# The second pass's division joins the projection stage, and three loads are issued a stage earlier

**Trace summary.** One profiled execution on the slowest core, in us unless ns is written; L12 is line 12 of the kernel. 1 busy time (PEld: TensorE's weight loads), 2 busy tenths in 40 slices (PEclk: granted clock), 3 DMA queues, 4 the chain that ended last, 5 costly groups with the idle time before them and its releaser, 6 DMA issues. The chain is left out here.

```text
span 4258.6 us, 62841 instructions
## 1 busy us (share of the span) xinstructions
PE 2838.8 (67%) x19910; PEld 2522.2 (59%) x19911; DVE 2954.4 (69%) x7062; ACT 1294.5 (30%) x1568; POOL 2649.5 (62%) x2665
## 2 busy tenths in 40 slices
PE   3677677767645566666558466666666657997688
PEld 2666566666645555555556355555565547886566
DVE  4767777776765666666656577777778777996545
ACT  2323223232334444444441122223222223444100
POOL 3777777777557777777770677777777723554000
PEclk7666565666666767777779677777777768998799
DMA  3222222222135555555551333333333314451453
GB/s 74 60 62 62 61 62 59 62 61 62 44 95 141 145 135 135 133 143 144 141 148 30 90 104 104 104 104 104 103 105 104 105 46 104 113 118 44 155 148 87
DMA packets 163300, 415.60 MB, mean 98 GB/s; under 512 B 61300, under 2 KB 88272, under 8 KB 156841
## 3 DMA queue, kind: packets, MB, share of 16 engines
q0 software_dynamic: 95296, 224.30, 20.3%
q1 hardware_dynamic: 64404, 187.52, 16.9%
q10 hardware_dynamic: 3432, 1.61, 0.1%
HBM read 345.77 MB, written 67.48 MB: 97 GB/s over the span
## 5 line engine op out<-in xcount | busy, mean ns | idle before, releaser
L560 POOL DMA_INDIRECT e21G<-table,e21src x858 | 826.2, 963 | 386.3 <-issue 255.0
L560 POOL DMA_INDIRECT e0G<-table,e0src x858 | 817.8, 953 | 310.7 <-issue 255.7
L1534 POOL DMA_INDIRECT t1G<-table,t1idx x806 | 763.2, 947 | 301.8 <-issue 241.4
L1609 PE MATMUL t1psW<-t1CO,t1G 128*128 128x192 f32 x1612 | 433.4, 432 | 239.4 <-issue 222.5
L1609 PEld LDWEIGHTS t1psW<-t1CO,t1G 128*128 128x128 f32 x1612 | 370.4, 258 | 245.9 <-issue 226.6
L593 PE MATMUL e0psQ<-Q,e0OT 121*128 x1716 | 305.4, 317 | 39.6 <-issue 35.1
L593 PEld LDWEIGHTS e0psQ<-Q,e0OT 121*128 121x128 f32 x1716 | 303.3, 280 | 45.1 <-issue 45.1
L600 PE MATMUL e21psQ<-Q,e21OT 121*128 x1716 | 243.6, 290 | 100.7 <-DVE e21G L844 60.9
L2288 POOL TENSOR_TENSOR e22Z<-e22Z,e22C 121x847 f32<-121x847 f32 (+1 forms) x104 | 200.2, 1956 | 166.5 <-ACT e22Z L2279 166.5
L1860 DVE TENSOR_TENSOR t1AT<-t1AT,t1psW 128x192 f32 x186 | 65.2, 351 | 337.8 <-PE t1psW L1609 337.2
L600 PEld LDWEIGHTS e21psQ<-Q,e21OT 121*128 121x128 f32 x1716 | 210.0, 195 | 135.0 <-DVE e21G L844 89.7
(11 more groups left out here) (451 smaller groups left out, 6043.1 us busy)
## 6 DMA issues: line engine op xcount, KB each, us to landing
e22C<-counts SPq DMA_DIRECT2D x26, 1487.0 KB
llC<-planes SPq DMA_DIRECT2D x52, 743.5 KB
Q<-in_type_p SPq DMA_DIRECT2D x62, 416.0 KB
counts<-X SPq DMA_DIRECT2D x13, 1487.0 KB
planes<-SKIP SPq DMA_DIRECT2D x26, 743.5 KB
counts<-RES SPq DMA_DIRECT2D x13, 1487.0 KB
e0G<-table,e0src POOLq DMA_INDIRECT x858
e21G<-table,e21src POOLq DMA_INDIRECT x858
```

Of the source, the lines that this page charges most:

```text
L560: nc.gpsimd.indirect_dma_start(out=G[:, u, t, 0:width], out_offset=None, in_=table, in_offset=bass.IndirectOffsetOnAxis(ap=src[:, u, t:t + ...
L1534: nc.gpsimd.indirect_dma_start(out=G[:, q % 2, t, :], out_offset=None, in_=table, in_offset=bass.IndirectOffsetOnAxis(ap=idx[:, q * GT + t ...
L1609: mmi = nc.tensor.matmul(psW[:, k % 2, 0:WIN * NBAS], G[:, q % 2, t, :], CO[:, k % 2, i].rearrange("p b w -> p (b w)"), start=(i == 0), st ...
```

**Starting point.**

| | us |
|---|---|
| measured, median of 3 runs (4256.74 to 4264.48) | 4259.27 |
| the profiled execution's own time | 4260.4 |
| its span | 4258.6 |
| TensorE busy (matmuls) | 2838.8, 67% |
| VectorE busy | 2954.4, 69% |
| GpSimd busy | 2649.5, 62% |
| ScalarE busy | 1294.5, 30% |

**Computes.**

```python
# layer 1 (relations): every edge gathers its source row
z = x[src]; a = w_comp[etypes]
msg = sum(a[:, b:b+1] * (z @ weight[b]) for b in range(8)) * norm
agg = segment_sum(msg, dst)
...
# layer 2: two transformer convolutions, of 8 heads, then of 1 head of width 128
q, k, v = x @ Wq + bq, x @ Wk + bk, x @ Wv + bv
alpha = (q[dst] * k[src]).sum(-1) / sqrt(ch)
ea = exp(alpha - segment_max(alpha, dst)[dst])
attn = ea / (segment_sum(ea, dst)[dst] + 1e-16)      # the division
out = segment_sum(attn[:, :, None] * v[src], dst) + (x @ Ws + bs)
```

**Patch.**

- Relation stage: the tile of source indices (128 x 806) is allocated outside the first attention pass and loaded at that pass's start.
- The weights and biases of the second projection are loaded at the start of the second attention pass.
- The division stage (f21) is gone. The projection stage divides block by block on VectorE (three blocks ahead of the first output, then four ahead), and GpSimd adds the skip rows to each divided block.
- In the projection, ScalarE takes over the writing of keys and queries (the query bias is scaled once beforehand), and the two PSUM buffers are released by separate semaphores.
- The ring of counts is allocated ahead of the projection stage, which loads its first two blocks; dense attention loads the rest.

```diff
+PRELOADED = 2
...
-        attention_pass(g, "e0", tab[132], 132, 4, True)
-        relation_tiles(g, "t1", tab[128], tab[256])
+        with ExitStack() as ctx:
+            g["idx"] = ctx.enter_context(nc.sbuf_tensor("t1idx", [128, NT], I32))
+            attention_pass(g, "e0", tab[132], 132, 4, True)
+            relation_tiles(g, "t1", tab[128], tab[256])
...
-        attention_pass(g, "e21", tab[256], 256, 8, False)
-        transformer_finish(g, "f21", 8, last=False)
         with ExitStack() as ctx:
+            g["turned_consts"] = tuple(ctx.enter_context(nc.sbuf_tensor("p22" + n, shape, F32))
+                                       for n, shape in (("w", [D, 4, D]), ("col", [D, 2]), ("bias", [BN, 2 * D])))
+            attention_pass(g, "e21", tab[256], 256, 8, False)
+            g["C"] = ctx.enter_context(nc.sbuf_tensor("e22C", [BN, 4, NB, BN], F32))
...
-            project_turned(g, "p22", 2, RES)
+            project_turned(g, "p22", RES)
             dense_attention(g, "e22")
# attention_pass, sync engine, behind the loads of the first two tiles' sources
             if gat:
+                sp.dma_start(g["idx"][:], a["src_cols"]).then_inc(S["index_in"], 16)
...
+            if not gat:
+                w, col, bias = g["turned_consts"]
+                for i, n in enumerate("kqvs"):
+                    sp.dma_start(w[:, i, :], a[f"L2_gnn_W{n}2"]).then_inc(S["consts"], 16)
...
# relation_tiles
-            sp.dma_start(idx[:], a["src_cols"]).then_inc(S["idx_in"], 16)
...
-            pool.wait_ge(S["idx_in"], 16)
# project_turned
         def _(sp):
-            for i, n in enumerate("kqvs"):
-                sp.dma_start(w[:, i, :], a[f"L2_gnn_W{n}{c}"]).then_inc(loaded, 16)
...
+            for b in range(PRELOADED):
+                sp.dma_start(C[:, b].rearrange("p h d -> p (h d)"), g["counts"][b]).then_inc(S["counts_in"], 16)
+            sp.wait_ge(S["counts_in"], 16 * PRELOADED)
...
         def _(act):
+            act.wait_ge(S["scaled"], 1)
+            for b in range(NB + 1):
+                if b < NB:
+                    act.wait_ge(S["turned"], b + 1)
+                    if b >= 2:
+                        act.wait_ge(S["keys_made"], b - 1)
+                    nc.scalar.copy(xT[:, b % 2, :], psX[:, b % 2, 0:BN]).then_inc(S["copied"], 1)
+                if b >= 1:
+                    u, at = (b - 1) % 2, slice((b - 1) * BN, b * BN)
+                    act.wait_ge(S["keys_made"], b)
+                    nc.scalar.activation(kT[:, at], psZ[:, u, 0:BN], ACT.Identity, bias=col[:, 0:1])
+                    nc.scalar.activation(qT[:, at], psZ[:, u, BN:2 * BN], ACT.Identity, bias=colq[:], scale=SCALE).then_inc(S["keys_used"], 1)
+
+        @block.gpsimd
+        def _(pool):
             for b in range(NB):
+                pool.wait_ge(S["divided"], b + 1)
+                nc.gpsimd.tensor_tensor(source[:, b, 0:D], source[:, b, 0:D], SKIP[:, b, :], ALU.add).then_inc(S["rows_ready"], 1)
...
+            def divide(b):
+                y = source[:, b, 0:D].rearrange("p (h c) -> p h c", h=H)
+                V.tensor_tensor(y, y, part[:, b, :].unsqueeze(2).broadcast_to([BN, H, D // H]), ALU.mult).then_inc(S["divided"], 1)
+
+            V.tensor_scalar(part[:], source[:, :, D:D + H], 1e-16, None, ALU.add)
+            V.tensor_scalar(colq[:], col[:, 1:2], SCALE, None, ALU.mult).then_inc(S["scaled"], 1)
+            dve.drain()
+            V.reciprocal(part[:, 0:4], part[:, 0:4])
+            dve.drain()
+            for b in range(3):
+                divide(b)
+            V.reciprocal(part[:, 4:NB], part[:, 4:NB])
+            dve.drain()
+            divide(3)
             V.memset(VAL[:, :, D:D + 1], 1.0)
-            dve.wait_ge(loaded, 128)
             for b in range(NB):
...
-                V.tensor_scalar(kT[:, at], psZ[:, u, 0:BN], col[:, 0:1], None, ALU.add)
-                V.tensor_scalar(qT[:, at], psZ[:, u, BN:2 * BN], col[:, 1:2], float(D) ** -0.5, ALU.add,
-                                ALU.mult).then_inc(used, 1)
+                if b + 4 < NB:
+                    divide(b + 4)
+                dve.wait_ge(S["values_made"], b + 1)
+                V.tensor_tensor(VAL[:, b, 0:D], psY[0:BN, b % 2, 0:D], bias[:, 0:D], ALU.add)
+                V.tensor_tensor(SKIP[:, b, :], psY[0:BN, b % 2, D:2 * D], bias[:, D:2 * D], ALU.add).then_inc(S["values_used"], 1)
# dense_attention
-            for b in range(NB):
+            for b in range(PRELOADED, NB):
...
-                act.wait_ge(counts_in[u], (b // RING) * 16 + 16)
+                if b >= PRELOADED:
+                    act.wait_ge(counts_in[u], (b // RING) * 16 + (16 if u >= PRELOADED else 0))
```

More of the change, by code:

```diff
@@ L509, in attention_pass @@
                  "ends_turned", "local_ready", "local_turned", "local_taken", "picked", "distance_taken", "carry_ready", "carry_turned", "diff_ready", "weights_done", "values_ready",
-                 "sums_done", "sums_free", "merge_ready", "merge_done", "pe_waited", "consts", "squared", "one_set", "act_waited", "exp_wanted", "exp_made", "root_wanted", "rooted", "row_ready")
+                 "sums_done", "sums_free", "merge_ready", "merge_done", "pe_waited", "consts", "squared", "one_set", "act_waited", "exp_wanted", "exp_made", "root_wanted", "rooted", "row_ready", "index_in")
         S = {n: sem(n) for n in names}
@@ L527, in _ @@
                     sp.dma_start(aff[:, i, :], a[n].partition_broadcast(BN)).then_inc(S["consts"], 16)
+            if not gat:
+                w, col, bias = g["turned_consts"]
+                for i, n in enumerate("kqvs"):
+                    sp.dma_start(w[:, i, :], a[f"L2_gnn_W{n}2"]).then_inc(S["consts"], 16)
+                    b = a[f"L2_gnn_b{n}2"]
+                    if i < 2:
+                        sp.dma_start(col[:, i:i + 1], b.rearrange("(p a) -> p a", a=1)).then_inc(S["consts"], 16)
+                    else:
+                        sp.dma_start(bias[:, (i - 2) * D:(i - 1) * D], b.partition_broadcast(BN)).then_inc(S["consts"], 16)
             bufs = [(dst3, "dst_p")]
@@ L545, in _ @@
                     load_edges(sp, a, src[:, u, :], "src_p", e, sources_in[u])
+            if gat:
+                sp.wait_ge(S["index_in"], 16)
             pairs = g["n_pairs"](sp)
@@ L549, in _ @@
                 sp.sem_inc(S["waited"], 1)
+            if not gat:
+                sp.wait_ge(S["consts"], 128)
         @block.gpsimd
@@ L1385, in relation_tiles @@
         G = sb("G", [128, 2, GT, D])
-        idx = sb("idx", [128, NT], I32)
+        idx = g["idx"]
         dst = sb("dst", [128, NT + GT], I32)
@@ L1459, in relation_tiles @@
         iol, ioh = psI[:, 0:BN], psI[:, BN:BN + 2 * NB]
-        S = {n: sem(n) for n in ("idx_in", "consts", "weights_split", "types_far", "types_ready", "coef_made", "products_ready", "summed", "added", "x_turned",
+        S = {n: sem(n) for n in ("consts", "weights_split", "types_far", "types_ready", "coef_made", "products_ready", "summed", "added", "x_turned",
                                  "x_copied", "rows_done", "rows_used", "widest", "widest_turned", "ready", "totalled", "cum_ready", "started",
@@ L2105, in _, with project_turned @@
                 dve.sem_inc(S["step_done"], 1)
-def project_turned(g, name, c, source):
-    nc, a, Q, SKIP, eye, dense = (g[k] for k in ("nc", "a", "Q", "SKIP", "eye", "dense"))
+def project_turned(g, name, source):
+    nc, SKIP, eye, dense, C = (g[k] for k in ("nc", "SKIP", "eye", "dense", "C"))
     kT, qT, VAL = dense
+    w, col, bias = g["turned_consts"]
+    H, SCALE = 8, float(D) ** -0.5
     with ExitStack() as ctx:
@@ L2114, in project_turned @@
         sem = phase_semaphores(nc, ctx, name)
-        w = sb("w", [D, 4, D])
-        col = sb("col", [D, 2])
-        bias = sb("bias", [BN, 2 * D])
         xT = sb("xT", [D, 2, BN])
+        part = sb("part", [BN, NB, H])
+        colq = sb("colq", [D, 1])
         psX = ctx.enter_context(nc.psum_tensor(name + "psX", [128, 2, 512], F32))
@@ L2121, in project_turned @@
         psZ = ctx.enter_context(nc.psum_tensor(name + "psZ", [128, 2, 512], F32))
-        loaded, turned, copied, made, used = (sem(n) for n in ("loaded", "turned", "copied", "made", "used"))
+        S = {n: sem(n) for n in ("divided", "rows_ready", "turned", "copied", "values_made", "keys_made", "values_used", "keys_used",
+                                 "scaled", "counts_in")}
         block = ctx.enter_context(nc.Block())
@@ L2135, in _ @@
+            sp.wait_ge(S["counts_in"], 16 * PRELOADED)
         @block.tensor
         def _(pe):
-            pe.wait_ge(loaded, 128)
             for b in range(NB + 1):
                 if b < NB:
+                    pe.wait_ge(S["rows_ready"], b + 1)
                     if b >= 2:
-                        pe.wait_ge(copied, b - 1)
-                    nc.tensor.transpose(psX[:, b % 2, 0:BN], source[:, b, 0:D], eye[0:BN, 0:BN]).then_inc(turned, 1)
+                        pe.wait_ge(S["copied"], b - 1)
```

(15 more changed lines are left out.)

**After the run.** Change in run time: -0.73%.

The kernel took 4231.45 us (median of 4 runs, 4228.77 to 4232.9), against 4258.59 us before (median of 4 runs, 4256.74 to 4264.48). The medians are 27.1 us apart; the ratio on record is 0.9927, with a 95% interval of 0.9915 to 0.9939, which is 31 us less, between 26 and 36. The profiled executions' spans are 4258.6 and 4228.3 us, 30.3 us apart, and that difference can be followed through the trace.

What follows compares the result with a forecast made beforehand. Where the change acts, the prediction took stages as serial, each ending in a barrier with nothing overlapping. Gains of 16 + 3 + 12 + 3 = 34 us gave 4225 us, range 4217 to 4236.

Steps and rivals of the forecast that it cites:

- Before the first transpose: forecast 16: Second attention pass to projection: first transpose an estimated 1.7 us after the stage's start, some 16 us less.
- The projection: forecast 3: Projection, about 1.27 us a block: keys and queries move to ScalarE, 2 to 4 us less, say 3.
- The forecast's way to a slower kernel: Projection: GpSimd's adds and VectorE's divisions block each other, 26 blocks wait 1.3 us or more, about 4270 us; slower 0.02.
- The counts: forecast 12: Dense attention's start: with two blocks loaded during the projection, the mask starts almost with the stage, about 12 us less.
- The relation stage: forecast 3: Relation stage's start: indices loaded a pass earlier let gathers start about 3.5 us earlier, counted as 3.
- the fourth piece of the sum: Relation stage: the 3 us counted for loading the indices in the pass before.
- the loads moved into the passes: Attention passes: the moved loads are small beside 41 us of gathering per step, so no loss.

**Why the prediction was right, and which steps missed.**

The forecast was 4225 us, from 34 us in four pieces (16, 3, 12 and 3); 4231.45 us were measured.

**The main cause.** The kernel is faster because the stretch from the second attention pass's last write to dense attention's first mask fell from 65.4 to 33.3 us, with nothing overlapping it: 32.1 us, against a difference of 30.3 us between the two traces. In these traces dense attention gave 4.3 us back, and the parts ahead of and behind this stretch brought 2.5.

**Before the first transpose: forecast 16, measured 16.1 us.** The whole division, its barrier and the weights' loads were serial; after the change the first transpose waits for one sum, a reciprocal of four blocks, one block's division and one GpSimd addition: 1.75 us, where the forecast had 1.7. With the division put back into a stage of its own the first transpose came 8.9 us later; with the weights loaded by the projection the first product came 6.2 us later. So both lay on the path, the division with the larger part.

**The projection: forecast 3, measured 4.1 us.** With keys and queries on ScalarE, VectorE's three operations take 0.28 to 0.29 us each, and blocks follow each other about 1.0 us apart (the values of two successive blocks are written at 3486.97 and 3487.95). The term was a little undersized. The forecast's way to a slower kernel, GpSimd's additions and VectorE's divisions holding each other up, did not come: one addition takes 0.46 us, one division 0.29, and from block 2 on TensorE never waits for them. (Its price was off too: 26 waits of 1.3 us are 34 us, which gives about 4259 us; the 4270 named would take 1.7 us a block.) In the last 25 us of the projection TensorE is now busy for 24.2 us and VectorE for 16.0, so it is TensorE that sets the pace. No run put keys and queries back on VectorE, so that their move brought the 4.1 us is read from the trace and not shown by itself.

**The counts: forecast 12, measured 12.0 us at the first mask, with 1.6 us given back before the first multiplication.** The step that missed is a silent one, that a time won at dense attention's start is won in full. The first of two things that ate into it is shown, the second is not the change's doing as far as the runs tell:

- While the counts were late, GpSimd's addition of 7.3 us at the stage's start ran beside a VectorE that had nothing to do. With the counts there, VectorE's first fold of two SBUF operands met it and took 2.67 us instead of 0.66. With the addition left out the fold took 0.66 us, and the first multiplication came 2.0 us earlier behind the first mask. From the first mask to the first multiplication 1.6 us net were lost, in both executions of the changed dense attention (25.05 and 25.03 us, against 23.48 before); VectorE's wait of 0.77 us for the second block's mask is gone. Whether the 2.0 us reach the end of the kernel is not shown: from the second pass's last copy to the end it took 746.2 us without the addition, and 750.7 and 746.3 in two executions with it.
- Further on, TensorE's clock fell to 1.2 GHz after an idle gap in four pairs of blocks instead of three, at about 1.64 us each; from the first to the last multiplication dense attention took 339.1 us against 336.4. The fourth fall is 1.5 of these 2.7 us, and the interval before the last block, 12.65 us against 11.59, another 1.1. The same dense attention in the run with only the index load moved took 336.6 us with three falls, so these 2.7 us are within what one execution to the next may show.

With the counts loaded by dense attention as before, the mask came 11.7 us later, and the end 6.1 us later against the changed kernel's trace, 10.5 against the execution with only the index load moved. From the second pass's last copy to the end the kernel before took 778.9 us and these two executions 750.7 and 746.3: 28.2 and 32.6 us less, on either side of the 31 us (16, 3 and 12) that the forecast had for this part. So it is not shown that the full kernel lost more than the 1.6 us above.

The Trainium skill, page "SBUF — State Buffer", section "SBUF: two separate sides", says that VectorE and GpSimd share a pair of ports under an exclusive lock, which a VectorE operation with two SBUF inputs needs when GpSimd reads SBUF, and that the one that comes second is blocked until the other's instruction ends. The traces agree: the fold ended just behind the addition, and took a quarter of the time without it.

**The relation stage: forecast 3; 3.5 us at the stage's start, lost in the spread.** With the index load put back there, the gathers started 4.07 us after the stage's first VectorE instruction instead of 0.61. But from the first to the last gather the same relation stage took 1040.7 us after the change and 1044.1 us with the load put back, so such a gain does not show in the total. In the two traces compared here 2.1 us were left by the end of the second pass. But the changed kernel and the five runs that kept the early load wrote that pass's last copy between 3477.6 and 3483.2 us, and the kernel before at 3479.7, so it is not shown that the fourth piece of the sum reached the end; there the closeness of the total is in part luck. The first pass was 1.4 us longer than before with the early load, and just as long without it: the loads moved into the passes did no measurable harm, as forecast.

**The parts do not add up.** At the first mask, putting back the division, the weights' loads and the counts' load cost 9.2, 6.5 and 11.7 us. At the end they cost 2.5, -0.4 and 6.1 us against the changed kernel's trace, and 6.9, 4.0 and 10.5 against the execution with only the index load moved, which has the same instructions from the second pass's last copy on. Even the upper figures make 21.4 us, of 27.4 at the first mask. The total of the change is sure (ratio 0.9927, 0.9915 to 0.9939); what each part is worth at the end is known to some 4 us only.

**What to carry to other kernels.**

Between two stages with a barrier, add up what runs alone: loads whose data have long been there, and an operation over all blocks of which the next stage needs only the first. Both can be read from the timeline to a microsecond. But a time won at the entrance of a long stage has to be followed to that stage's end: look for what used to run unseen in the wait (here a 7.3 us GpSimd operation), and undo each part by itself before giving it a price. Profile the unchanged stage twice before that: here two executions of the same dense attention and last layer lay 4.4 us apart, as much as several of the prices asked for.

**What was not expected of the hardware.**

An operation on GpSimd stretched one VectorE operation fourfold (2.67 against 0.66 us), while VectorE operations with one input in PSUM beside it kept their time (1.99 us for three, before and after the change).

A wait of 8.6 us put in front of the division cost 2.1 or 6.5 us in the end, by which of the two executions without it is taken. Kernels with the same instructions in dense attention took 332.9 to 339.1 us there, with TensorE's clock falling to 1.2 GHz after equal idle gaps of 1.78 us in some pairs and not in others. The Trainium skill, page "TensorE: Matmul & The Clock Gate", section "What's actually happening", says that the clock is gated to half or full rate by how busy the engine has lately been; the two levels are in the rows, 0.50 and 1.00. What tells the gaps apart stays open here.
